# A prologue ordered by need, a planner over all steps, and eight products that nobody reads

## The chip, the cores and the metric

The kernel runs on one core of a Trainium2 chip. Its engines are TensorE (PE, products and transpositions), VectorE (DVE), ScalarE (ACT), GpSimd (POOL) and SyncE (SP, which issues most DMAs). Each engine runs its own instruction list in order; semaphores tie the lists together. The metric is device time in microseconds (us) of one execution; the median over the timed runs counts.

## The reference

A block with adaptive layer norm on x of shape (2, 1024, 128), all in fp32:

```python
mod = (silu(c) @ wmod).reshape(2, 6, 1, 128)          # sa, ca, ga, sb, cb, gb; ga, gb kept at 0.25 or more in size
h = layernorm(x) * (1 + ca) + sa
q, k, v = split(h @ c_attn_w.T + b)                   # 16 heads of 8
q, k, v = q @ q2l_w.T + b, k @ kv2l_w.T + b, v @ kv2l_w.T + b     # latent 32 per head
q, k = rope(q), rope(k);  q = q @ wqk_w.T + b
y = softmax(causal(q @ k.T / sqrt(32))) @ v @ l2o_w.T + b
x = x + ga * (y @ cproj_w.T + b)
h = layernorm(x) * (1 + cb) + sb
s = h @ w_router                                      # the upper half of the 1024 tokens of each batch by s:
x = x + gb * (h + [s in upper half] * sigmoid(s) * (gelu(h @ W1 + b1) @ W2 + b2))
```

## The kernel before, in words

**Units.** Four heads of one batch are a unit; there are 8 (`NU`), all with the same work, and 12 steps (`NC`) per unit. `HALVES = [1, 0]`: the queries 512 to 1023 are phase 0 (8 steps), the queries 0 to 511 phase 1 (4 steps). A step is one block of 128 keys against 512 queries: PE computes scores for two pairs of heads (line 1143), ACT takes the exponentials (490) into a ring of three buffers (`probs`), GpSimd zeroes what the causal mask cuts off (671), and two steps later PE sums the values (1157) in one PSUM bank.

**Row maxima.** Ahead of that, each unit's rows need their maxima. 38 pieces (`MAXES`, `NM`), 27 for phase 0 and 11 for phase 1, each a product of queries and keys (1118, on the diagonal with a mask, 1122) that DVE reduces (825). At a phase's end DVE forms the negative maxima (`row_minima`, 835 to 840), PE transposes them (`turn`, 1131), ACT copies them out and sends them by a DMA as two more rows of the stacked queries, against ones in the keys, so that the score product subtracts the maximum.

**Preparation.** The latent projections of a unit are 8 products (`proj`, 1098), ACT copies them out with their bias (466), GpSimd rotates them (628, 630; for unit 0 DVE, 950, 953), PE maps q (`wqk`, 1104), and q and k are split into a high and a low part (ACT 474, 482; DVE 817; GpSimd 637). SP stores the parts to the DRAM tensor `operands` (356, 358) and loads them back in the shape that the products want (`load_keys` 364, `load_first_queries` 369; later queries from ACT's queue): 1.5 MB each way for each half of a unit. The projections read `s8`, which SP loads (336) from the DRAM tensor `q8_scratch`; for unit 0 straight from the tile `q8`, which lies in `stack[1]`. The scratch is stored in two DMAs of 2 MB (344).

**Order.** While unit t runs its scores, unit t+1's maxima and unit t+2's preparation are set between them by `plan(t)`, which shares the maxima over the steps in proportion to an estimate of ACT's work. Before unit 0 stands a stretch t = -1 of 12 steps with unit 0's 38 maxima and unit 1's preparation. The maxima of unit t+1 begin at step 1, the turn of phase 0 stands at a step's end, that of phase 1 at the end of step 11. Products other than scores and values go round the PSUM banks 4, 5, 7, and PE waits with the next until the bank's reader is done.

**Late work.** `LATE` puts the output projection, second norm, router and MLP of token blocks 0 and 1 (batch 0) into units 6 and 7; `TAIL` is the list behind the last unit, for blocks 3 and 2 (`ORDER`). yT is a transposition of y, x1 the projection and the residual, z the normalisation (a square root of ACT with a table load), zT and router the transposition and scores, compare and rank the choice of tokens (DVE compares, 64 products of one column), f1, gelu, f2 the MLP, fin the last sum. GpSimd's `residual` forms `gb * h + x` in three passes.

## Time and profile before

| | |
|---|---|
| timed runs | 485.22 us median of 3 (483.4 to 485.34) |
| profiled execution | 481.89 us, of it the span 480.0 us |
| busy, share of the span | PE 84%, DVE 65%, ACT 56%, GpSimd 41%; PE weight loads 48% |
| mean granted clock of PE | 0.911 of 2.4 GHz |
| unit 0's first row-max product | 59.7 us |
| unit 0's first scores | 98.4 us |
| units 1 to 5 | 40.0 us each |

Times of rows are us from the span's start. A row of the timeline has start, length, engine, line, operation, output and inputs, count, and in square brackets how long the engine sat idle before it and which instruction ended that. "PEclk" is the granted clock as a share of 2.4 GHz, so 0.50 is 1.2 GHz. A 128x512 product of fp32 operands appears as two records. Busy time is the time that an engine executes; register, semaphore and DMA-issuing instructions are left out of it.

### The profile page before, as it was taken

Reading aid. Unit: us, or ns where it says so; the run is one execution under the profiler, and the core shown is the slowest. Engines: PE = TensorE matmul, PEld = TensorE weight load, DVE = VectorE, ACT = ScalarE, POOL = GpSimd, SP = SyncE. Lnnn points to the kernel's source line nnn. Section 1 sums busy time; section 2 is a strip of 40 time slices with the busy share of each in tenths; the row PEclk is TensorE's granted clock in tenths of the full one; section 3 lists DMA queues with packets and bytes.
Section 4 is the critical chain, followed back from the end, with each engine's and each line's share of the span. In section 5 each row is a group of like instructions: output and inputs, shape, how many; then the busy total and the mean of one; then the engine's idle time right before and its main releaser. Section 6 shows DMA issues by size and latency. Waiting matters only on the chain.

```text
span 480.0 us, 7033 instructions
## 1 busy us (share of the span) xinstructions
PE 400.8 (84%) x2354; PEld 232.4 (48%) x2354; DVE 310.7 (65%) x671; ACT 267.0 (56%) x398; POOL 196.3 (41%) x184
## 2 busy tenths in 40 slices
PE   0884097759999999999999999999799798897595
PEld 0641064435555555455555555555454454375355
DVE  6786178926775875785787587578467841713766
ACT  2354025337657666666865766666654657823370
POOL 8000063435456377566745637556302110116600
PEclk9995555958999999999999999999999979999588
DMA  8159993693476379178547637914830000000011
GB/s 277 71 167 382 258 263 92 224 269 100 132 243 156 132 199 262 68 195 256 146 131 241 158 131 199 262 69 128 256 81 1 1 3 1 1 1 0 1 44 46
DMA packets 25890, 67.80 MB, mean 141 GB/s; under 512 B 2272, under 2 KB 7040, under 8 KB 22624
## 3 DMA queue, kind: packets, MB, share of 16 engines
q1 hardware_dynamic: 23376, 56.25, 39.0%
q10 hardware_dynamic: 2480, 11.11, 8.9%
q8 instruction: 20, 0.33, 0.3%
q14 instruction: 14, 0.11, 0.1%
HBM read 34.84 MB, written 30.41 MB: 136 GB/s over the span
## 4 chain that ended last, share of the span: by engine, by line
PE 54%; DMA 15%; DVE 13%; ACT 6%; issue 5%; POOL 3%; SPq 2%; ACTq 1%; DVEq 0%
PE ps L1118 14%; DMA stack<-operands 12%; PE ps L1157 10%; PE ps L1143 9%; DVE pm L825 4%; PE ps L1104 4%; ACT probs L490 3%; PE ps L1216 3%; PE ps L1207 3%; PE ps L1098 2%; PE ps L1122 2%; POOL parts L637 2%; DMA xs<-in_x 1%; PE ps L1195 1%; DMA s<-stack 1%
## 5 line engine op out<-in xcount | busy, mean ns | idle before, releaser
L825 DVE TENSOR_REDUCE pm<-ps 128x1 f32<-128x512 f32 (+3 forms) x304 | 192.1, 659 | 92.1 <-PE ps L1122 69.9
L490 ACT ACTIVATE probs<-ps 128x1024 f32<-128x1024 f32 (+1 forms) x192 | 152.0, 811 | 80.6 <-PE ps L1143 80.0
L1118 PE MATMUL ps<-stack 96*128 96x512 f32 (+3 forms) x384 | 140.4, 414 | 30.6 <-DMA stack<-operands 21.3
L1143 PE MATMUL ps<-stack 128*128 128x512 f32 (+3 forms) x384 | 116.6, 389 | 2.4 <-ACT probs L490 2.0
L1118 PEld LDWEIGHTS ps<-stack 96*128 96x128 f32 x384 | 72.1, 203 | 94.9 <-issue 77.3
L628 POOL TENSOR_TENSOR rope<-rope,tables 128x512 f32<-128x512 f32 x56 | 71.0, 1277 | 99.7 <-ACT rope L466 99.7
L671 POOL TENSOR_SCALAR_AFFINE_SELECT probs<-probs 128x512 f32<-128x512 f32 x64 | 40.6, 635 | 150.4 <-ACT probs L490 150.4
L1157 PE MATMUL ps<-probs,vu 128*32 128x512 f32 (+3 forms) x768 | 82.4, 502 | 5.0 <-ACT oc L521 5.0
L1143 PEld LDWEIGHTS ps<-stack 128*128 128x128 f32 x384 | 68.1, 197 | 17.9 <-issue 8.5
L466 ACT ACTIVATE rope<-ps,consts 128x512 f32<-128x512 f32 x64 | 43.3, 686 | 32.7 <-PE ps L1098 32.4
L1122 PE MATMUL ps<-maskb,identb 128*128 128x128 bf16 (+2 forms) x176 | 47.6, 270 | 0.0
L630 POOL TENSOR_TENSOR rope<-rope 128x512 f32<-128x512 f32 x28 | 35.7, 1275 | 2.2
L1098 PE MATMUL ps<-s,wsplit 96*128 96x512 f32 x64 | 32.7, 524 | 0.7 <-DMA s<-stack 0.7
L1122 PEld LDWEIGHTS ps<-maskb,identb 128*128 128x128 bf16 x176 | 18.1, 103 | 25.3 <-issue 19.5
L1157 PEld LDWEIGHTS ps<-probs,vu 128*32 128x32 f32 x768 | 15.5, 108 | 22.9 <-issue 10.5
L1104 PE MATMUL ps<-rope,weights 128*128 128x512 f32 x32 | 21.0, 744 | 5.5 <-DVE rope L953 5.5
L817 DVE SCALAR_TENSOR_TENSOR parts<-ps,bqk,parts 128x512 fp32r<-128x512 f32 x16 | 12.0, 750 | 14.6 <-ACT parts L474 14.6
L637 POOL TENSOR_TENSOR parts<-rope,parts 128x512 fp32r<-128x512 f32 x14 | 17.9, 1275 | 3.3 <-ACT parts L482 3.3
L1098 PEld LDWEIGHTS ps<-s,wsplit 96*128 96x128 f32 x64 | 14.4, 226 | 7.7 <-issue 6.8
L474 ACT ACTIVATE parts<-ps,bqk 128x512 fp32r<-128x512 f32 x16 | 11.0, 687 | 12.4 <-PE ps L1104 11.9
L860 DVE RECIPROCAL recd<-ps 128x16 f32<-128x16 f32 x16 | 4.0, 251 | 21.1 <-PE ps L1166 21.1
L1207 PE MATMUL ps<-late,weights 128*128 128x512 f32 x32 | 16.1, 649 | 0.4 <-ACT parts L556 0.4
(134 smaller groups left out, 371.9 us busy)
## 6 DMA issues: line engine op xcount, KB each, us to landing
operands<-parts SPq DMA_DIRECT2D x32, 512.0 KB, 2.8
stack<-operands SPq DMA_DIRECT2D x20, 768.0 KB, 9.2
stack<-operands ACTq DMA_DIRECT2D x12, 768.0 KB, 7.6
operands<-parts SPq DMA_DIRECT2D x32, 256.0 KB, 3.3
s<-q_scratch SPq DMA_DIRECT2D x21, 256.0 KB, 4.4
q_scratch<-stack SPq DMA_DIRECT2D x2, 2048.0 KB, 9.5
xs<-in_x SPq DMA_DIRECT2D x4, 256.0 KB, 7.1
tables<-in_tables SPq DMA_DIRECT2D x1, 1024.0 KB, 10.2
```

Source lines behind the costliest of these rows:

```text
L466: nc.scalar.activation(rope[:, rot, rope_at(u, a, half)], ps[:, prep_bank(u, "proj", n), :], ACT.Identity, bias=bias).then_inc(proj_ev, 1)
L490: nc.scalar.activation(probs[:, c % RING, 2 * pair:2 * pair + 2, 0:w], E[pair][:, :, 0:w], ACT.Exp).then_inc(exp_done, 1)
L628: nc.gpsimd.tensor_tensor(r, r, table[:, n:n + 512], ALU.mult).then_inc(rope_step, 1)
L630: nc.gpsimd.tensor_tensor(rope[:, 0, n:n + 512], rope[:, 0, n:n + 512], rope[:, 1, n:n + 512], ALU.add).then_inc(rope_done, 1)
L671: nc.gpsimd.affine_select(out=p, in_=p, compare_op=ALU.is_ge, fill=0.0, base=0, pattern=[[0, G], [1, 128]], channel_multiplier=-1).then_in ...
L825: nc.vector.tensor_reduce(pm[v % 2][:, i // 4, i % 4, j:j + heads, part], ps[:, work(t, "max", m), 0:heads * w].rearrange("p (j n) -> p j ...
L1098: mm(bank_free("proj", n, u, bank=prep_bank(u, "proj", n)), wsplit[:, 2 * a + rot, :], s8[:, a, 512 * half:512 * half + 512], start=True, ...
L1104: mm(bank_free("wqk", ph, u, bank=prep_bank(u, "wqk", ph)), wqk, rope[:, 0, rope_at(u, 0, half)], start=True, stop=True).then_inc(wqk_mm, 1)
L1118: ins = mm(bank[:, j, :], st[0:SR, 0, i // 4, j0 + j, 128 * (i % 4):128 * (i % 4) + 128], st[0:SR, 1, part, j0 + j, 0:w], start=True, stop ...
L1122: ins = mm(bank[:, :, w - 128:w], identb[:], maskb[:].rearrange("p (o n) -> p o n", o=1).to_broadcast([128, heads, 128]), start=False, sto ...
L1143: ins = mm(E[pair][:, n, 0:w], st[:, 1, k // 4, j, 128 * (k % 4):128 * (k % 4) + 128], st[:, 0, q, j, off:512], start=True, stop=True)
L1157: ins = mm(O[32 * j:32 * j + 32, off:512], vu[t % 2][:, k, j, :], probs[:, c % RING, j, 0:w], start=(k == 0), stop=(c in LAST), skip_group ...
```

## The change

1. **SP.** `s8` of unit 0 is loaded by halves (`load_first_s8`), and `q8_scratch` is stored by blocks of 512 tokens (`store_q8`, 1 MB each); the stores of blocks 2 and 3 stand behind unit 0's operand loads. The keys of half 0 are staged and loaded before its queries. The 1 MB copy between the two stacks' lower rows, and the memset that fed it, are gone; scores read 98 rows of the stacks and not 128.
2. **Prologue on PE, ACT, DVE.** Blocks 0 to 2 are projected, then unit 0's latent projections, then block 3. DVE reads unit 0's projections from PSUM (bias and table in one instruction), without ACT's copy. The gate arithmetic is GpSimd's (17 small instructions), and stands at its start. The output map stands in front of the maxima.
3. **Eight products that nobody reads** (`warm`, `ones` by `tables`, 128x512 in fp32): two ahead of unit 0's first projection, one ahead of its q map, five ahead of its first row-max product.
4. **Plan.** `plan()` runs over all 96 steps. Unit 0's maxima 0 to 30 stand in a list `PRE`, with unit 1's preparation set between them; maxima 31 to 37 go to unit 0's steps 0 to 2, unit 1's 38 to its steps 3 to 11. A turn stands in the step after its last maximum, behind the second scores and ahead of the values; so that of phase 1 falls into step 0 of the next unit.
5. **Late work.** yT and x1 of blocks 0 and 1 stand at steps 0 to 3 of unit 6, their two square roots are one instruction at step 6. rank 0, fin 0 and fin 1 move from the tail into unit 7. In the tail x is added by PE into x1's bank (8 products by the identity), the norm reads that bank, the residual is 8 products by a diagonal matrix of `gb` into the same bank, f1 and gelu are interleaved by product, and a square root that nobody reads loads the table early. In unit 7 GpSimd forms the residual of blocks 0 and 1 behind zT.

The core of the diff:

```diff
+NM_PRE = NM_END[0] + 4
+MAX_AT = {0: (0, 2), 1: (3, NC - 1), **{v: (NC * (v - 1) + 1, NC * v - 1) for v in range(2, NU)}}
+BEHIND = {4: [("rows", 0, 0)], 6: [("proj", 0, 1), ("proj", 1, 1)], 8: [("rows", 1, 0), ("proj", 2, 1)],
+          9: [("proj", 3, 1)], 10: [("rows", 2, 0)], 12: [("wo", 0, 0)], 16: [("wqk", 0, 1)], 17: [("proj", 4, 1)],
+          18: [("proj", 5, 1)], 22: [("wqk", 1, 1)], 23: [("proj", 6, 1)], 24: [("proj", 7, 1)],
+          NM_END[0] - 1: [("turn", 0, 0)]}
+PRE = [x for m in range(NM_PRE) for x in [("max", m, 0)] + BEHIND.get(m, [])]
...
-            nc.gpsimd.memset(stack[0][SR:128].bitcast(F32), 0.0).then_inc(tails, 1)
-            pool.wait_ge(tails, 1)
-            nc.gpsimd.memset(stack[0][SR:SR + 2, 1].bitcast(F32), 1.0).then_inc(tails, 1)
+            nc.gpsimd.memset(stack[0][SR:SR + 2, 1].bitcast(F32), 1.0).then_inc(key_ones, 1)
...
+                    nc.vector.scalar_tensor_tensor(out=rope_tile(0, a, half, rot), in0=ps[:, BANK["proj", i, 0], :],
+                                                   scalar=cols[:, QB + 2 * a + rot:QB + 2 * a + rot + 1],
+                                                   in1=table[:, 512 * half:512 * half + 512], op0=ALU.add,
+                                                   op1=ALU.mult).then_inc(first_ev, 1)
...
+            def warm(n, bank):
+                tile = bank_free("warm", 0, 0, bank=bank)
+                for _ in range(n):
+                    mm(tile, ones[:], tables[:, 0:512], start=True, stop=True, skip_group_check=True)
...
+                elif kind == "z" and k != 1:
+                    both = 2 if k == 0 else 1
+                    act.wait_ge(stats2, 4 * (k + both))
+                    q = slice(4 * i, 4 * (i + both))
+                    nc.scalar.activation(std[:, q], mv[:, q, 1], ACT.Sqrt, bias=epsc[:, 0:1]).then_inc(std2, both)
...
+                    if k >= 2:
+                        for n in range(4):
+                            mm(bank[:, 128 * n:128 * n + 128], ident, xs[:, 4 * i + n, :], start=(n == 0), stop=False,
+                               skip_group_check=True)
```

SP's list around unit 0's operands, from the first stores and loads on (`operands` is the staging tensor, `q_scratch` the scratch). Before:

```order
8 L344 DMA q_scratch<-stack 512x1x1024
9 L344 DMA q_scratch<-stack 512x1x1024 [waits qkL_done,qkH_done]
10 L356 DMA operands<-parts 128x2x512 [waits qL_done,qH_done]
11 L358 DMA operands<-parts 128x512
12 L356 DMA operands<-parts 128x2x512 [waits kL_done,kH_done]
13 L358 DMA operands<-parts 128x512
14 L336 DMA s<-q_scratch 32x2x1024 [waits proj_mm,q8_out0]
15 L336 DMA s<-q_scratch 32x2x1024 x2
16 L369 DMA stack<-operands 96x2048 [waits q_staged1]
17 L364 DMA stack<-operands 96x2048 [waits k_staged1]
```

Now:

```order
8 L359 DMA q_scratch<-stack 512x1x512 [waits qkL_done,qkH_done]
9 L345 DMA s<-stack 32x2x512 [waits qkL_done,qkH_done]
10 L345 DMA s<-stack 32x2x512 x2
11 L359 DMA q_scratch<-stack 512x1x512 [waits qkL_done,qkH_done]
12 L370 DMA operands<-parts 128x2x512 [waits qL_done,qH_done]
13 L372 DMA operands<-parts 128x512
14 L370 DMA operands<-parts 128x2x512 [waits kL_done,kH_done]
15 L372 DMA operands<-parts 128x512
16 L383 DMA stack<-operands 96x2048 [waits q_staged1]
17 L378 DMA stack<-operands 96x2048 [waits k_staged1]
```

Two stores of half the size stand ahead of the staging; the other two come at rows 26, behind the last load of unit 0. `s8` of unit 1 moved behind the first two loads.

PE's list from unit 0's projections to its first row-max product. Before, the maxima follow the projections directly:

```order
14 L1098 MATMUL ps<-s,wsplit 128x512 x4
15 L1104 MATMUL ps<-rope,weights 128x512
16 L1098 MATMUL ps<-s,wsplit 128x512 x2
17 L1104 MATMUL ps<-rope,weights 128x512
18 L1098 MATMUL ps<-s,wsplit 128x512 x2
19 L1118 MATMUL ps<-stack 128x128 x4
```

Now (1098 is `warm`, 1178 the projections, 1184 the q map, 1086 and 1090 block 3, 1101 to 1105 the value map):

```order
12 L1098 MATMUL ps<-tables,ones 128x512 x2
13 L1178 MATMUL ps<-s,wsplit 128x512 x4
14 L1098 MATMUL ps<-tables,ones 128x512
15 L1184 MATMUL ps<-rope,weights 128x512
16 L1178 MATMUL ps<-s,wsplit 128x512 x4
17 L1086 MATMUL ps<-probs,extra 128x512 x2
18 L1090 MATMUL ps<-extra,probs 128x128 x4
19 L1184 MATMUL ps<-ynat,weights 128x512
20 L1101 MATMUL ps<-extra 128x128
21 L1103 MATMUL ps<-extra 128x1
22 L1105 MATMUL ps<-yb,weights 128x1
23 L1098 MATMUL ps<-tables,ones 128x512 x5
```

The five products stand behind row 22, which waits for DVE, and ahead of the first maximum.

## Rows read from the trace of the kernel before

**Rows 1.** Stages: from:to, length, busy and count of five engines, PEclk, DMA share, GB/s.

```profile
34.00:60.00 26.00, 7.20 (x14) 3.24 (x14) 11.21 (x19) 7.24 (x12) 0.00 (x0) 0.54 0.97 327
59.70:84.50 24.80, 22.10 (x58) 13.90 (x59) 19.34 (x38) 9.94 (x22) 12.28 (x10) 0.51 0.71 185
84.50:95.30 10.80, 8.88 (x40) 5.39 (x38) 10.47 (x22) 3.57 (x7) 5.37 (x5) 1.00 0.65 206
98.40:144.00 45.60, 40.60 (x217) 23.83 (x218) 28.16 (x49) 27.94 (x39) 22.52 (x22) 0.86 0.63 179
264.00:304.00 40.00, 38.29 (x238) 21.30 (x237) 28.33 (x52) 27.09 (x40) 22.60 (x23) 1.00 0.61 179
344.00:392.20 48.20, 41.17 (x250) 23.58 (x250) 32.39 (x78) 26.76 (x36) 5.04 (x9) 0.93 0.17 41
392.20:437.90 45.70, 41.04 (x274) 22.97 (x270) 12.82 (x37) 29.42 (x42) 5.92 (x10) 1.00 0.01 2
437.90:480.00 42.10, 29.63 (x259) 20.64 (x256) 28.27 (x85) 14.09 (x21) 14.71 (x12) 0.79 0.09 26
```

**Rows 2.** Timeline, 7 to 12 us, GpSimd and DVE.

```profile
7.79 3.51 POOL L618 MEMSET stack<- 2x4096 f32 x1
...
9.25 2.07 DVE L730 TENSOR_SCALAR sig<-sig 128x2 f32<-128x2 f32 x1
```

**Rows 3.** Timeline, 26 to 62 us, SP's queue and PE.

```profile
27.29 2.20 SPq L336 DMA_DIRECT2D s<-stack  x3
...
33.94 1.16 PE L1098 MATMUL ps<-s,wsplit 96*128 96x512 f32 x4 [0.68 <-DMA s<-stack]
...
37.31 2.07 PE L1104 MATMUL ps<-rope,weights 128*128 128x512 f32 x2 [2.20 <-DVE rope L953]
...
49.09 0.42 SPq L364 DMA_DIRECT2D stack<-operands  x1
...
59.73 1.08 PE L1118 MATMUL ps<-stack 96*128 96x128 f32 x4 [13.26 <-DMA stack<-operands]
```

**Rows 4.** The page: a costly group (count, busy, mean ns, idle), then DMA issues.

```profile
L628 POOL TENSOR_TENSOR rope<-rope,tables 128x512 f32<-128x512 f32 x56 | 71.0, 1277 | 99.7 <-ACT rope L466 99.7
...
stack<-operands SPq DMA_DIRECT2D x20, 768.0 KB, 9.2
...
q_scratch<-stack SPq DMA_DIRECT2D x2, 2048.0 KB, 9.5
```

**Rows 5.** Timeline, 66 to 100 us.

```profile
82.56 1.65 PE L1050 MATMUL ps<-extra,ones 128*128 128x512 f32 x2
...
84.48 5.05 DVE L825 TENSOR_REDUCE pm<-ps 128x1 f32<-128x512 f32 x8 [0.30 <-PE ps L1118]
...
90.84 1.25 ACTq L513 DMA_DIRECT2D stack<-nmT  x1
...
93.73 0.47 PE L1118 MATMUL ps<-stack 96*128 96x512 f32 x1
...
98.39 1.19 PE L1143 MATMUL ps<-stack 128*128 128x512 f32 x2 [0.39 <-ACT nmT L507]
```

**Rows 6.** Timeline, 104 to 112 us, PE.

```profile
104.75 1.12 PE L1118 MATMUL ps<-stack 96*128 96x128 f32 x4 [3.46 <-DMA stack<-operands]
```

**Rows 7.** Timeline, 211 to 227 us, PE.

```profile
213.47 0.28 PE L1131 MATMUL ps<-consts,nms 128*32 128x128 f32 x1 [0.55 <-DVE nms L840]
```

**Rows 8.** Timeline, 376 to 393 us.

```profile
380.22 1.28 ACT L490 ACT_TABLE_LOAD   x1
...
383.15 0.41 PE L1118 MATMUL ps<-stack 96*128 96x384 f32 x1 [2.24 <-DVE pm L825]
```

**Rows 9.** PE by line from 441.9 to 443.7, then timeline from 461.

```profile
L1224 PE MATMUL ps<-onesb,rope 128*128 128x1 bf16 x32 | 1.7, 164 | 0.8 <-DVE xs L920 0.8
...
465.55 7.31 PE L1216 MATMUL ps<-w2g,parts 128*128 128x128 f32 x64
...
474.75 2.19 DVE L940 SCALAR_TENSOR_TENSOR late<-late,wsel,extra 128x128 f32<-128x128 f32 x8
```

More of the change, by code:

```diff
@@ L95 @@
+JOBS = {(NC * (u - 2) + c, p): (*work, u) for u in range(2, NU) for (c, p), work in PREP.items()}
 ROPE_STEP = {1: (0, 1), 2: (0, 0), 3: (1, 1), 5: (1, 0)}
@@ L97 @@
 KL_STEP = {6: 1, 8: 0}
-STEP_COST, COPY_COST, HIGH_COST, JOB_COST, LATE_COST, BEFORE_COST, MAX_COST = 400, 600, 600, 650, 800, 2000, 90
-def plan(t):
-    prep, first = t + 2 < NU, FIRST_MAX if t >= 0 else 0
-    act = [(G * w + STEP_COST + COPY_COST * (c in COPY_STEP) if t >= 0 else BEFORE_COST) +
-           HIGH_COST * (c in KH_STEP and prep) +
-           JOB_COST * sum(JOBS.get((c, p), ("norm", 0))[0] != "norm" and prep for p in range(2)) +
-           LATE_COST * len(LATE.get((t, c), ())) for c, (_, _, _, _, w) in enumerate(CHUNKS)]
-    cost = [max_width(i, part) * n + MAX_COST for _, i, part, _, n in MAXES]
-    steps, m, at, phases = [], 0, 0, 0
-    for c in range(NC):
-        mine = []
-        while m < NM and c >= first and at + cost[m] / 2 < sum(cost) * sum(act[first:c + 1]) / sum(act[first:]):
-            at += cost[m]
-            mine.append(("max", m))
-            m += 1
-        order = []
-        for left, rest in ((4, [("scores", 0)]), (3, [JOBS.get((c, 0)), ("scores", 1)]),
-                           (2, [("values", 0)]), (1, [JOBS.get((c, 1))])):
+NM_PRE = NM_END[0] + 4
@@ new lines, with plan, act_cost @@
+MAX_AT = {0: (0, 2), 1: (3, NC - 1), **{v: (NC * (v - 1) + 1, NC * v - 1) for v in range(2, NU)}}
+STEP_COST, COPY_COST, HIGH_COST, JOB_COST, LATE_COST, MAX_COST = 400, 600, 600, 650, 800, 90
+SQRT_COST = 2600
+COPY_STEP = [(LAST[ph] + LAG + 1) % NC for ph in range(2)]
+def plan():
+    def act_cost(g):
+        t, c = divmod(g, NC)
+        return (G * CHUNKS[c][4] + STEP_COST + COPY_COST * (c in COPY_STEP) + HIGH_COST * (c in KH_STEP and t + 2 < NU) +
+                JOB_COST * sum((g, p) in JOBS for p in range(2)) + sum(LATE_COST + SQRT_COST * (x == ("z", 0)) for x in LATE.get((t, c), ())))
+    maxes, turns = {}, {}
+    for v, (first, last) in MAX_AT.items():
+        items = list(range(NM_PRE if v == 0 else 0, NM))
+        cost = [max_width(i, part) * n + MAX_COST for _, i, part, _, n in MAXES]
+        act = [act_cost(g) for g in range(first, last + 1)]
+        at, total = 0, sum(cost[m] for m in items)
+        for g in range(first, last + 1):
+            while items and (g == last or at + cost[items[0]] / 2 < total * sum(act[:g - first + 1]) / sum(act)):
+                m = items.pop(0)
+                at += cost[m]
+                maxes.setdefault(g, []).append(("max", m, v))
+                if m + 1 in NM_END:
+                    turns.setdefault(g + 1, []).append(("turn", NM_END.index(m + 1), v))
+    steps = []
+    for g in range(NC * NU):
+        t, c = divmod(g, NC)
+        mine, order = list(maxes.get(g, ())), []
+        norm = [("norm", 1, t - 1)] if c == 3 and t else [("norm", 0, t)] if c == NC - 1 else []
+        for left, rest in ((4, [("scores", 0, t)]), (3, [JOBS.get((g, 0))] + [("scores", 1, t)]),
+                           (2, turns.get(g, []) + [("values", 0, t)]), (1, [JOBS.get((g, 1))] + norm)):
@@ L734, in _ @@
             normalise_first(1)
+            for i in range(2, QD):
+                dve.wait_ge(x_in[i], 16)
+                norm_stats(i, stats)
             dve.wait_ge(mod_mm, 1)
@@ new lines, in _ @@
+            transposes(0)
+            modulation()
+            pe.wait_ge(qkv_in, 16)
+            for i in range(3):
+                transposes(i + 1)
+                project_block(i)
+            pe.wait_ge(wsplit_done, 4)
+            warm(2, BANK["proj", 0, 0])
+            for n in FIRST_PROJ[:4]:
+                project(0, n)
+            warm(1, BANK["wqk", 0, 0])
+            map_q(0, 0)
+            for n in FIRST_PROJ[4:]:
+                project(0, n)
+            project_block(3)
@@ new lines, in _ @@
+            map_q(0, 1)
+            value_map()
+            pe.wait_ge(memsets, 9)
+            for kind, n, u in PRE:
+                if kind == "max":
+                    if n == 0:
+                        warm(5, BANK[kind, n, u])
+                    max_scores(u, n)
+                elif kind == "turn":
+                    turn(u, n)
+                elif kind == "wqk":
+                    map_q(u, n)
+                elif kind == "rows":
+                    rows(n)
+                elif kind == "wo":
+                    output_map()
+                else:
+                    project(u, n)
```

746 lines of the change are left out of this document (399 added, 347 removed).

## Prediction

> **What bounds the kernel now.** I read the page's 40 slices first. TensorE (PE) is at 9 tenths from slice 11 to slice 29, so there the kernel is bound by PE; on both sides of that the slices are ragged and the clock row shows 5 and 8, so time lies there. A table by stage makes it exact [rows 1]. A unit (four heads of one batch) takes 40.0 us in the middle with PE busy 38.3 of them at a granted clock of 1.00: no edit of order can win much there. But unit 0's scores begin only at 98.39 [rows 5], unit 0 itself takes 45.6, unit 6 48.2, and 42.1 us follow the last value product. Cut at the scores' starts, the execution is 98.4 + 45.6 + 5 x 40.0 + 48.2 + 45.7 + 42.1 = 480.0 us.
>
> Why 98.4? The timeline shows PE idle for 13.26 us before unit 0's first row-max product at 59.73, ended by the load of the operands [rows 3]. The DMA engines were busy 0.97 of 34 to 60 at 327 GB/s [rows 1]: two stores of 2 MB each to the scratch tensor, 9.5 us to land [rows 4], went into the queue before the 1.5 MB that unit 0 stages and the 1.5 MB that it loads back. In that idle time the clock fell to 1.2 GHz (0.54 of full over the stretch, 0.51 over the next 24.8 us, where PE is busy 22.1) [rows 1]. When it is back at 2.4 GHz (84.5 to 95.3), VectorE (DVE) is busy 10.47 of 10.8 and is the bound: eight row maxima in 5.05 us, 0.63 each [rows 1, 5].
>
> **The change, part by part, as a sum of stages.** The profiled execution took 481.89 us for its span of 480.0; the median of the three timed runs is 485.22, 3.3 above it. I work with the span and take the difference off the median.
>
> *To unit 0's first row-max product (59.73 now).* The GpSimd memset over 32 partitions, and the 3.51 us one behind it, leave the way of DVE: its 128x2 instruction at 9.25 took 2.07 us for two elements a lane and ended at 11.32, when the memset of 7.79 did (11.30) [rows 2]; it heads the chain to the modulation, and all of it but some 0.2 goes, 1.9 us. The Trainium skill ("SBUF — State Buffer", SBUF: two separate sides) calls the port pair that DVE and GpSimd share an exclusive lock that is held for a whole instruction. By that rule the trace agrees, and the change's own new GpSimd work, 17 small gate instructions, could hold DVE up in the same place; the sum with it is one microsecond or two less gain. I keep 1.9, bounds 0 and 2.1. The loads of the split q and k (three, from 27.29, used at 33.94 [rows 3]) are half as large for the half that is wanted first but queue behind a 1 MB store: +1.1 gain, bounds -2.4 (1 MB at half of the 9.5 us of 2 MB, less the time since its issue) to +3. So projections at about 31. From there to the q map is 33.94 to 37.31, 3.4 us, with a ScalarE (ACT) copy, two products and an add; now DVE reads PSUM itself: 2.7. Map, q parts and k parts then are ready near 37.5. Now the keys' load is issued at 49.09 and the product waits for it until 59.73, 10.6 us behind the full queue [rows 3]; with it empty I take 3.5 us to stage and 8 for the two loads (9.2 is the page's median for one amid others [rows 4]): landed at 49. The stores' second half comes behind these loads. But the changed DVE order has to end its prologue first: rotations of both halves, the parts of q, block 3's low parts, output map and constant, nearly 10 us of instructions behind 37.5 plus two waits for products, 50. PE waits at the output constant's second product for DVE (49), and only then do five products that nobody reads come in PE's order, ahead of max 0. One such product, 128x512 in fp32, takes 1.65 us at 1.2 GHz [rows 5]; at 2.4 half of that. Five cost 8.3 at the low level, 4.1 at the high one; I take one or two slow and the rest fast, 5.4. First max product: 54.4, **5.3 saved**; bounds 49.5 to 60.
>
> *To unit 0's first scores (38.7 us now, 59.73 to 98.39).* Only 31 of the 38 maxima stand ahead of the scores and the turn of phase 0 follows max 26 at once. DVE: 27 x 0.63 = 17.0, two q parts 1.5, gated output map 0.5, row minima 0.75, about 1.2 of waits: 21. Then the transposition, its copy, a DMA issue of 1.25 [rows 5] and its landing: 3.2, against which maxima 27 to 30 run. With 1 us for the start: 25.3, **13.4 saved**. The gate arithmetic that stands between those maxima now is GpSimd's. This holds if PE is at 2.4 GHz. If it is not, the stretch at 0.51 is the nearest row: PE busy 22.1 of 24.8 for some 20 maxima and half of the other products [rows 1]; 31 maxima would take some 33 us.
>
> *Unit 0 (45.6 now).* The 3.46 us wait for unit 1's keys at 104.75 [rows 6] goes if they land before step 3. Their path: GpSimd's twelve rotations at 1.28 [rows 4], first after max 6 (about 60), last near 77, two low parts to 80, then 1.3 of issues and 9.2 for a load [rows 4]: 90.5. Step 3 begins three steps of 3.4 after 79.7: 90. So the wait is 0, bounds 0 to 4. Seven maxima are added, 0.47 each on PE at most [rows 5], some overlapped: +2.8. The turn moves: -0.5 (next paragraph). 44.4, **1.2 saved**, bounds -3 to +4. I leave the half clock at its start (before: 12 us of it) as it is.
>
> *Units 1 to 5.* The orders are the same row by row but for the turn. PE waits 0.55 at it in each unit for DVE [rows 7]; in the new order it stands one step later, when DVE is done, behind the second scores and ahead of the values. **2.5 saved** (5 x 0.5), bounds -5 to +3.
>
> *Unit 6 (48.2).* Output projection of blocks 0 and 1 moves from steps 6 to 8 to steps 0 to 3, where nothing is prepared for a later unit, and the two square roots become one. Now each costs a table load there and one back (1.28 each [rows 8]); two of the four go, 2.6 of ACT. PE idled 2.24 us for DVE behind that [rows 8], and from 384 on the clock was low: the last 8 us of the unit show 8.2 us of busy PE that do at the full clock some 4.8. I take **5.0 saved**, bounds 1 (clock still lost) to 7. By the Trainium skill ("ScalarE: Activation LUTs", What ACT_TABLE_LOAD costs) a switch costs a drain besides the load, 2.66 in all, which would give 5.3 for the two; the trace shows the next instruction 0.02 us behind the load, so by the row it is 2.6.
>
> *Unit 7 (45.7).* The 64 products of the first rank move in from the tail: behind step 9; in the tail they take 1.7 (two interleaved groups of 32, 1.7 each [rows 9]); part of it fills waits for ACT. **1.2 lost**, bounds 0 to 2.5.
>
> *Tail (42.1).* The rank's 1.7 goes; x is added by 8 products into PSUM instead of by DVE, the square root's table is loaded early (1.28), and GpSimd's residuals become 8 products. The second compare gets its scores about 4 us earlier, but PE's list (router, f1, res, f2, rank, f2) is then the bound, and it now ends with an f2 of 3.7 us (half of 7.31) behind the rank and four final instructions of 0.27 [rows 9]. **2.0 saved**, bounds -1 to +6.
>
> Sum: 5.3 + 13.4 + 1.2 + 2.5 + 5.0 - 1.2 + 2.0 = 28.2. Profiled execution 481.89 - 28.2 = 453.7; against the median 485.22 - 28.2 = **457.0 us**.
>
> **Rivals.**
> - *The clock stays low.* For: in the trace the clock stayed at 1.2 GHz for 24.8 us although PE was busy 22.1 of them [rows 1], and five products are few. Against: 40 us units run at 1.00 with PE no busier than 0.96, and the products leave no gaps between them. It gives the products 8.3 instead of 5.4 and the next stretch 33 instead of 25.3: +10.6, 467.6.
> - *More than forecast.* Clock kept at 2.4 GHz also at unit 0's start and in the tail, where 0.79 was granted [rows 1]: 42.1 x 0.21 x 2 at most is 17 us of low clock, of which PE bound a third. 4 to 9 us more: 448 to 453; taken as 450.
> - *The loads come no earlier.* The change doesn't do what it says if the two 1 MB stores ahead of unit 0's staging hold the queue as before. Against: 4 MB took 34 to 50, 2 MB that start 2 us earlier end near 34. It would leave 59.7 as the start: +5.3, 462; inside the range.
> - *Slower.* The turn now stands ahead of the values in its step. If DVE is behind with the maxima there, PE waits for the minima with the values queued behind it, those hold the ring of three probability buffers, and ACT's exponentials stop too. For: DVE is at 28.3 of 40 us and unit 0 now packs 38 maxima in nine steps. Against: 0.55 us of wait today with one step less of slack. It beats the gain from 28.2 / 7 = 4.0 us a unit on; at 5 it gives 492.
>
> **How the numbers follow.** Forecast (450 to 464, the loads' rival among it) 0.63; low clock (464 to 474) 0.18; more than forecast (443 to 450) 0.12; slower 0.05; the rest, near no change, 0.02. The range 448 to 470 leaves out the slower case and the far ends of the two others, about 0.2. Half a percent (2.4 us) is about what a measurement of this kernel can tell from no change: faster by more than that 0.93, within it 0.02, slower 0.05.
>
> **What would show it.** In the changed profile: the first row-max product at 50 to 60 behind the five products of 128x512 and not behind a DMA; PEclk at 9 in the slices of 55 to 78; DVE busy there at over 0.9; first scores at 77 to 84; no wait for operands above 2 us in unit 0's step 3; no wait of PE at the transposition of minima in units 1 to 5 and 39.5 us per unit; one pair of table loads in unit 6, its length 42 to 45; the last value product near 411. It is wrong if unit 0's scores come after 88, if a middle unit is not between 39 and 41, or if the tail is under 36 us.

## The result: 464.9 us, ratio 0.961, and where the time went

The changed kernel takes 464.94 us in the median of four runs (463.99 to 469.51); the kernel before took 485.14 beside it (483.4 to 485.34). The ratio is 0.961 with a 95% interval of 0.954 to 0.968: 20.2 us faster. Forecast were 457.0 us and 448 to 470. The profiled execution took 463.99 us, span 462.1, 17.9 less than before; the forecast was 28.2 less. So the direction and the range held and the size missed by about a third, and the miss lies mostly in one stage. Now and then an execution falls into a slower state, at a lower granted clock and over 1.5% above the fastest of its kernel: the medians here are over all runs, the ratios leave the slow ones out, and the profiled executions of two experiments (unit 1's preparation earlier, unit 6 undone) were slow ones.

The changed kernel by stage. The cuts are its first row-max product, the first scores of units 0, 1, 6 and 7, and the last value product; columns as in [rows 1].

```profile
0.00:54.43 54.43, 33.98 (x111) 19.98 (x111) 34.60 (x109) 19.62 (x37) 8.64 (x22) 0.87 0.71 218
54.43:86.73 32.30, 25.13 (x82) 13.38 (x80) 21.68 (x38) 9.60 (x16) 18.93 (x15) 0.85 0.73 234
86.73:131.44 44.71, 43.70 (x230) 24.69 (x230) 31.99 (x58) 27.28 (x39) 24.94 (x23) 0.88 0.78 216
131.44:330.65 199.21, 192.06 (x1180) 106.13 (x1181) 142.76 (x255) 135.81 (x200) 120.64 (x114) 1.00 0.59 174
330.65:373.14 42.49, 38.27 (x251) 22.32 (x250) 31.96 (x78) 23.86 (x33) 5.12 (x9) 1.00 0.19 45
373.14:424.67 51.53, 45.55 (x333) 25.72 (x331) 17.15 (x51) 29.51 (x42) 12.55 (x15) 0.94 0.04 12
424.67:462.10 37.43, 28.76 (x229) 21.97 (x228) 20.17 (x72) 14.41 (x22) 0.00 (x0) 0.95 0.05 14
```

In the kernel before, the first scores of units 1, 6 and 7 stand at 143.77, 343.99 and 392.21, and the last step's values at 437.49 (the cuts of [rows 1] lie within 0.5 us of these):

```profile
143.77 0.71 PE L1143 MATMUL ps<-stack 128*128 128x512 f32 x2
```

Against the forecast:

| stage | before | after | saved | forecast |
|---|---|---|---|---|
| to the first row-max product | 59.73 | 54.43 | 5.3 | 5.3 |
| from there to unit 0's scores | 38.66 | 32.30 | 6.4 | 13.4 |
| unit 0 | 45.38 | 44.71 | 0.7 | 1.2 |
| units 1 to 5 | 200.22 | 199.21 | 1.0 | 2.5 |
| unit 6 | 48.22 | 42.49 | 5.7 | 5.0 |
| unit 7 and what follows | 87.79 | 88.96 | -1.2 | 0.8 |
| sum | 480.0 | 462.1 | 17.9 | 28.2 |

The granted clock in the 40 slices of its page (11.55 us each) is low where [rows 1] had it low, but much shorter.

```profile
PEclk9997798579999999999999999999999999997998
```

The stretch that missed, in its timeline:

```profile
47.88 7.11 PE L1098 MATMUL ps<-tables,ones 128*128 128x512 f32 x10
54.43 0.96 PE L1198 MATMUL ps<-stack 96*128 96x128 f32 x4
...
55.66 2.81 DVE L870 TENSOR_REDUCE pm<-ps 128x4 f32<-128x512 f32 x5 [6.98 <-PE ps L1202]
...
59.55 0.71 PE L1178 MATMUL ps<-s,wsplit 96*128 96x512 f32 x2 [0.22 <-ACT bc L576]
...
63.14 0.69 DVE L870 TENSOR_REDUCE pm<-ps 128x1 f32<-128x512 f32 x1 [0.98 <-PE ps L1202]
...
79.00 1.91 SPq L353 DMA_DIRECT2D s<-q_scratch  x3
...
82.05 1.25 ACTq L509 DMA_DIRECT2D stack<-nmT  x1
...
86.18 0.66 PE L1198 MATMUL ps<-stack 96*128 96x384 f32 x1 [1.42 <-DMA stack<-nmT]
```

The reader is to see four things. The first row-max product stands behind the unread products, not behind a DMA ([rows 3] had 13.26 us there). DVE was idle for 6.98 us ahead of it: the products took the time in which it could have begun. Then PE waits for a bank that ACT has still to copy, and DVE in turn for PE (five such idle times of 0.46 to 0.98 us from 59 to 66, 3.4 in sum). And the row of minima, 16 KB, issued at 82.05 on ACT's queue, is waited for until 86.18 (the trace has its last semaphore event at 85.62, 3.6 us behind the issue), with three loads issued on SP's queue at 79.00 beside it. Those three are 256 KB each and belong to unit 2.

### The profile page after: what moved, and what is told of

Its sections match the earlier page's. It is cut to its first block, busy times and chain, and to the rows that moved or that the text cites. A ratio compares the mean times of both kernels' runs of the same rounds, so it can differ in the third digit from the quotient of the medians.

```text
span 462.1 us, 7187 instructions
## 1 busy us (share of the span) xinstructions
PE 407.4 (88%) x2402; PEld 234.2 (51%) x2402; DVE 300.3 (65%) x658; ACT 260.1 (56%) x389; POOL 190.8 (41%) x195
## 4 chain that ended last, share of the span: by engine, by line
PE 66%; DVE 11%; ACT 8%; issue 5%; DMA 4%; POOL 2%; SPq 2%; ACTq 1%; DVEq 0%; POOLq 0%
PE ps L1198 17%; PE ps L1237 15%; PE ps L1223 13%; PE ps L1184 4%; PE ps L1313 3%; PE ps L1202 3%; PE ps L1178 3%; DVE pm L870 3%; ACT probs L487 2%; ACT rope L464 2%; PE ps L1098 2%; PE ps L1253 1%; DMA xs<-in_x 1%; PE ps L1246 1%; DMA stack<-operands 1%
## 5 line engine op out<-in xcount | busy, mean ns | idle before, releaser
L1198 PE MATMUL ps<-stack 96*128 96x512 f32 (+3 forms) x384 | 136.2, 400 | 13.0 <-DVE pm L870 3.1
L1223 PE MATMUL ps<-stack 98*128 98x512 f32 (+3 forms) x384 | 114.7, 389 | 1.6 <-ACT probs L487 1.4
L1198 PEld LDWEIGHTS ps<-stack 96*128 96x128 f32 x384 | 69.0, 195 | 80.1 <-issue 74.5
L1223 PEld LDWEIGHTS ps<-stack 98*128 98x128 f32 x384 | 67.3, 198 | 17.5 <-issue 7.5
L464 ACT ACTIVATE rope<-ps,consts 128x512 f32<-128x512 f32 x56 | 38.3, 685 | 19.5 <-PE ps L1178 14.3
L1202 PE MATMUL ps<-maskb,identb 128*128 128x128 bf16 (+2 forms) x176 | 46.3, 263 | 0.0
L1178 PE MATMUL ps<-s,wsplit 96*128 96x512 f32 x64 | 30.0, 486 | 3.7 <-DMA s<-stack 2.9
L1184 PE MATMUL ps<-rope,weights 128*128 128x512 f32 x30 | 18.7, 708 | 0.5 <-DVE rope L1006 0.3
L659 POOL TENSOR_TENSOR parts<-rope,parts 128x512 fp32r<-128x512 f32 x14 | 17.9, 1282 | 0.5 <-ACT parts L479 0.5
L1313 PEld LDWEIGHTS ps<-w2g,parts 128*128 128x128 f32 x128 | 16.3, 209 | 1.7 <-issue 1.7
```

Source lines behind the costliest of these rows:

```text
L464: nc.scalar.activation(rope_tile(u, a, half, rot), ps[:, BANK["proj", n, u], :], ACT.Identity, bias=bias).then_inc(proj_ev, 1)
L1178: mm(bank_free("proj", n, u), wsplit[:, 2 * a + rot, :], s8[:, a, 512 * half:512 * half + 512], start=True, stop=True).then_inc(proj_mm, 1)
L1184: mm(bank_free("wqk", ph, u), wqk, rope_tile(u, 0, half, 0), start=True, stop=True).then_inc(wqk_mm, 1)
L1198: ins = mm(bank[:, j, :], st[0:SR, 0, i // 4, j0 + j, 128 * (i % 4):128 * (i % 4) + 128], st[0:SR, 1, part, j0 + j, 0:w], start=(j == 0), ...
L1202: ins = mm(bank[:, :, w - 128:w], identb[:], maskb[:].rearrange("p (o n) -> p o n", o=1).to_broadcast([128, heads, 128]), start=False, sto ...
L1223: ins = mm(E[pair][:, n, 0:w], st[0:SR + 2, 1, k // 4, j, 128 * (k % 4):128 * (k % 4) + 128], st[0:SR + 2, 0, q, j, off:512], start=True, ...
```

## Experiments

All times of places are from profiled executions. A ratio is against the kernel before, timed beside it. In the profiled executions of all experiments but the last, the first block of x reached DVE later than in the changed kernel, whatever had been edited: the 128x2 instruction behind it begins at 10.4 to 11.0 us and not at 9.16. A place counted from the span's start carries these 1.3 to 1.9 us; the length of a stage does not.

**Without the eight products.** `warm(...)` removed in all three places.

> The changed kernel without any of its eight products that nobody reads. Changed kernel: 464.9 us, first row-max product at 54.43, unit 0's scores at 86.7. Theory A (the products buy clock): the first row-max product comes near 48.5, but the granted clock of the stretch up to the scores falls from 0.85 to 0.5-0.6, the stretch grows from 32 to 38-42 us, scores at 87-90, total 465 to 469. Theory B (the products are only a delay in TensorE's line): VectorE stood idle for 6.98 us before its first maximum, so the stretch keeps its 32 us, scores at 80-81, total 459 to 460.

Measured: 464.81 us, ratio 0.963 (0.958 to 0.968), unit 0's scores at 86.81. Windows of 4 us, the granted clock third from the end, of the changed kernel:

```profile
48.00:52.00 4.00, 4.00 (x6) 1.71 (x6) 0.58 (x3) 3.48 (x12) 0.00 (x0) 0.50 1.03 334
52.00:56.00 4.00, 4.00 (x16) 2.20 (x14) 0.34 (x1) 1.62 (x3) 0.00 (x0) 0.87 1.03 229
56.00:60.00 4.00, 3.41 (x15) 1.84 (x14) 3.40 (x7) 0.59 (x1) 0.00 (x0) 1.00 0.87 280
```

The same windows of the kernel without the products, and its first row-max product in the timeline:

```profile
48.00:52.00 4.00, 0.59 (x2) 0.50 (x2) 1.68 (x8) 1.76 (x6) 0.00 (x0) 0.50 0.94 264
52.00:56.00 4.00, 3.46 (x14) 2.90 (x14) 1.88 (x3) 3.36 (x9) 0.00 (x0) 0.50 1.08 297
56.00:60.00 4.00, 4.00 (x10) 1.99 (x9) 2.19 (x5) 0.67 (x2) 0.00 (x0) 0.51 0.97 250
```

```profile
52.54 1.09 PE L1198 MATMUL ps<-stack 96*128 96x128 f32 x4 [2.80 <-DMA stack<-operands]
```

Both theories are half right. The products do bring the clock back, near 53 and not near 60. But the maxima then start 1.9 us later, and at the scores nothing is left of either. It is rather less than nothing: in this execution the x block was 1.7 us late, and the three others that had it late, with three banks, the eight products and no memset, have their scores at 87.56 to 88.40. They also hide that the operands land at 50.9 to 52.5 and not at 49.

**Without the five ahead of the first row-max product.** `if n == 0: warm(5, ...)` removed.

> The changed kernel without the five products ahead of row-max product 0, with the three ahead of the projections and the q map kept. Theory A (the five buy clock): first row-max product near 48, low clock behind it, total 464 to 468. Theory B (delay only): scores 6 us earlier, total 459. If this kernel and the one without all eight are equal, the three early ones do nothing.

Measured: 467.66 us, ratio 0.968 (0.962 to 0.975); first row-max product at 50.93 behind a wait of 2.25 us for its operands, scores at 84.85, but unit 0 1.6 us longer (46.3, clock 0.85). The total lies in theory A's range and the scores, 1.9 us sooner, between the two. The totals of the three kernels lie within their scatter (463.2 to 470.0): the five are worth nothing that these runs can tell.

**Seven banks for the work ahead of the scores.**

```diff
+WIDE, NARROW = (4, 5, 7, 0, 1, 2, 3), 6
+BANK.update({x: WIDE[n % 7] for n, x in enumerate([y for y in PRE if y != ("turn", 0, 0)][:-NARROW])})
```

> The changed kernel with seven PSUM banks (4, 5, 7, 0, 1, 2, 3) in turn instead of three for the work between the row maxima before unit 0's scores, the last six of them in three banks as before. Theory R (the 7 us by which the forecast of this stretch was short are the three banks: a product of other work holds a bank until ScalarE has copied it, and the row maxima behind it are late): the idle times of VectorE behind row-max products between 58 and 66 us (3.4 us in sum) go, scores 3 to 5 us earlier, total 460 to 462. Theory O (the order of TensorE's list and its clock, not the banks): scores within 1 us of 86.7, total 464 to 466.

Measured: 463.52 us, ratio 0.960 (0.954 to 0.965), scores at 82.95, 3.8 us sooner. DVE was busy 3.88, 3.12, 4.00 and 4.00 of each 4 us from 56 to 72. So the three banks were the main part of the miss: the minima are ready 20.7 us behind the first row-max product instead of 26.9. Theory R's total (460 to 462) did not come in the median, though its marks did, and by the ratios this kernel can't be told from the changed one. Behind the banks the other part grew: the loads for unit 2 now go out ahead of the row of minima.

```profile
74.84 2.59 SPq L355 DMA_DIRECT2D s<-q_scratch  x3
...
76.33 1.25 ACTq L511 DMA_DIRECT2D stack<-nmT  x1
...
82.40 0.66 PE L1200 MATMUL ps<-stack 96*128 96x384 f32 x1 [3.36 <-DMA stack<-nmT]
```

6.1 us from issue to use for 16 KB (5.5 to its last semaphore event). That it went out on another engine's queue did not help it. The Trainium skill ("DMA: Bandwidth & Descriptors", Issuing engines are not separate DMA queues) says that transfers issued by any engine run on the same 16 DMA engines and interleave; by that rule the trace agrees.

**The memset back.** GpSimd clears 32 partitions at the start again.

> The changed kernel with the GpSimd memset over 32 partitions put back ahead of its other one. Theory P (the memset held VectorE's first 128x2 instruction up, 2.07 us before and 0.14 after): that instruction takes about 2 us again, the first modulation product is 1.9 us later and all behind it too: total 466 to 467. Rival: what waits there is the vector of c or the x blocks, and the time stays at 464.5 to 465.5.

Measured: 470.19 us, ratio 0.975 (0.968 to 0.982). The changed kernel's rows, this kernel's, and the one of a kernel without the memset (the first rank behind the last value product, below):

```profile
7.95 0.87 DVE L766 BATCH_NORM_STATS2 bst<-xs 128x6 f32<-128x128 f32 x4 [1.45 <-DMA xs<-in_x]
...
9.16 0.14 DVE L791 TENSOR_SCALAR sig<-sig 128x2 f32<-128x2 f32 x1
```

```profile
7.76 3.51 POOL L650 MEMSET stack<- 2x4096 f32 x1
...
9.39 0.87 DVE L771 BATCH_NORM_STATS2 bst<-xs 128x6 f32<-128x128 f32 x4 [2.83 <-DMA xs<-in_x]
...
10.59 0.70 DVE L796 TENSOR_SCALAR sig<-sig 128x2 f32<-128x2 f32 x1
```

```profile
10.66 0.14 DVE L790 TENSOR_SCALAR sig<-sig 128x2 f32<-128x2 f32 x1
```

The two-element instruction took 0.70 us and ended at 11.29, with the memset (11.27); the two DVE groups ahead of it, also under the memset, took their 0.87 and 0.38 us as ever. The Trainium skill ("SBUF — State Buffer", SBUF: two separate sides) lets whichever of GpSimd and a DVE instruction that uses the shared port pair starts first keep the pair for its whole instruction, while the other fully blocks, and by that rule the trace agrees. But of the 2.0 us by which DVE is later here than in the changed kernel, the memset makes only 0.57; the other 1.4 are the rival's, a longer wait for x (2.83 us and not 1.45), which the kernels without the memset have too. So scores at 88.39, 1.7 us later, say nothing of the memset. It costs what is left of it when DVE gets there: 1.9 us where x is early, as in the kernel before, 0.57 here. Nor is the rest of the 5 us the memset's: in this execution unit 2 took 46.33 us at a clock of 0.85 (below).

**The first rank behind the last value product.** `rank 0`, `fin 0` and `fin 1` moved from unit 7's steps 9 and 10 to `TAIL`.

> The changed kernel with the first rank and the first two sets of final instructions back behind the last value product, as before (ahead of the second block's yT and behind its z). Unit 7 and what follows its scores take 89.0 us in the changed kernel against 88.9 before. Theory A (the 64 products of the rank are what makes unit 7 51.5 us instead of 45): unit 7 gets 2 us or more shorter and the part behind it 1.7 longer, total within 1 us. Theory B (they cost more in unit 7 than in the tail, since the clock falls behind them): total 1 to 4 us less. Theory C (they fill waits for ScalarE there): total 1 to 2 us more.

Measured: 467.25 us, ratio 0.965 (0.956 to 0.975): none of the gain of theory B shows in the timed runs. In its profile the scores come 1.7 us late, where nothing was edited (x late, and 1.25 us more in the stretch at a clock of 0.72 against 0.85). Unit 7 and what follows take 85.1 us, 3.9 less than in the changed kernel:

```profile
376.32:424.01 47.69, 41.50 (x269) 23.09 (x267) 13.60 (x40) 29.29 (x42) 12.44 (x15) 1.00 0.01 1
424.01:461.40 37.39, 28.74 (x293) 21.99 (x292) 22.69 (x83) 14.21 (x22) 0.00 (x0) 1.00 0.10 29
```

Not by the work moved (the second part is as long as before), but by the clock: in the changed kernel it falls right behind the 64 products of one column, which stand from 414.4 to 416.

```profile
412.00:416.00 4.00, 4.00 (x90) 3.55 (x88) 1.29 (x2) 1.61 (x3) 0.64 (x1) 1.00 0.00 0
416.00:420.00 4.00, 2.98 (x21) 1.61 (x18) 2.94 (x11) 1.78 (x4) 0.75 (x1) 0.79 0.22 70
420.00:424.00 4.00, 4.00 (x23) 1.51 (x23) 0.55 (x2) 0.57 (x2) 0.64 (x1) 0.50 0.21 66
```

It holds over kernels: the profiled executions of the ten with the rank in unit 7 took 87.8 to 89.5 us for the two parts, of the three without it 85.1 each. Whether the 1.0 us wait for ACT behind the rank or the narrow products bring the clock down isn't told apart.

**One late store early.** `store_q8(2)` ahead of unit 0's staging.

> The changed kernel with one of the two late 1 MB stores issued ahead of unit 0's staging. Without the five products the first row-max product waited for its operands until 50.9 and 52.5. Theory Q (unit 0's loads are late by what stands ahead of them in the DMA queue): the loads land 3 to 5 us later, the first row-max product comes at 55 to 58 and is now ended by a DMA, total 466 to 468. Rival (the queue is empty by then and the staging is bound by the issues and the parts): first row-max product stays at 54.4 and the total at 464 to 466.

Measured: 467.75 us, ratio 0.971 (0.960 to 0.982); first row-max product at 53.91, not behind a DMA. The total is in theory Q's range, but the theory fell at its own mark. Yet the five products cover the loads up to 53.9, so the run only says that one more megabyte does not delay them past that; it doesn't say that the order of the stores is worth nothing. Scores at 87.56, clock 0.72 in the stretch.

**Seven banks, unit 2's loads held until the row has landed.** `if u == 1: sp.wait_ge(row_in[1], 16)` ahead of `load_s8(2)`.

> Seven banks ahead of the scores, and the three loads of unit 2's split q and k issued only when the row of minima has landed. With seven banks alone that 16 KB transfer was issued at 76.33 and landed at 82.40, with those loads issued at 74.84 beside it. Theory Q (the small transfer waits behind the loads): it lands 2.5 to 3.5 us after its issue, scores at 79.5 to 80.5, total 458.5 to 461. Rival (6 us is its own latency): scores stay at 83, total 462 to 464.

Measured: 466.4 us, ratio 0.965 (0.956 to 0.974). The two stages around the scores (windows), then where unit 0 waits (timeline):

```profile
54.87:79.87 25.00, 20.42 (x81) 12.31 (x80) 20.72 (x38) 9.61 (x17) 17.72 (x15) 0.86 0.73 240
79.87:129.02 49.15, 44.99 (x231) 25.09 (x230) 31.55 (x56) 27.41 (x39) 26.02 (x23) 0.83 0.78 226
```

```profile
84.90 0.80 PE L1182 MATMUL ps<-s,wsplit 96*128 96x512 f32 x1 [3.37 <-DMA s<-q_scratch]
```

The loads, which wait for the row, go out at 78.78, 2.5 us behind its issue at 76.30: with no load beside it that is its landing. The stretch is 25.00 us, near the 25.3 of the forecast, once its two unseen waits are out. And nothing is gained (theory Q had 458.5 to 461), because unit 0 takes 4.0 us more than with seven banks alone: PE now waits for the loads that were held back. The two transfers compete, and whichever is put first makes the other late.

**The same with six unread products more.** Two behind each of the maxima 24, 26 and 30.

> As the kernel with seven banks and late loads, with six more products that nobody reads: two behind row-max product 24, two behind 26 and two behind 30, where TensorE waits for VectorE and for the row of minima. Theory C (the clock falls to half because TensorE stands idle for some 7 of 14 us there, and unit 0's first 12 us then run at half): granted clock of unit 0 0.95 to 1.00 instead of 0.87, its length 41 to 43 instead of 45, total 455 to 458. Rival (six products of 0.83 us are too few or in the wrong place): unit 0 stays at 45, total 459 to 463.

Measured: 463.84 us, ratio 0.962 (0.954 to 0.970). The clock stayed at 1.00 from 76 to 84, through the first scores at 81.05, then fell to 0.85 and 0.50 when PE, waiting for the same loads, was busy 1.19 of 84 to 88. Unit 0: 49.1 us at 0.90, so theory C missed in it and in the total. The fill works until the next wait; it can't stand in for missing operands.

**Seven banks, unit 1's preparation earlier.** `BEHIND` with the projections behind maxima 2 to 5, 11, 12, 17, 18, the q maps behind 10 and 16, rows and output map behind 19 to 28.

> Seven banks ahead of the scores, and unit 1's preparation (projections, q maps) put 4 to 7 row maxima earlier in that stretch, the three rows of constants and the output map behind it. In the kernel with seven banks the small transfer of the minima waited behind the loads for unit 2 and the scores began at 82.95; with those loads held back scores began at 79.87, but unit 0 took 49.2 us, since TensorE then waited 3.37 us for them. Theory Q (both waits are one queue, and only earlier work empties it): loads for unit 2 issued near 70, row of minima landed 3 us after its issue, scores at 79 to 80.5, unit 0 44 to 46 us, total 458 to 461. Rival (GpSimd's twelve rotations, not the order of TensorE, set when the loads go out): loads still issued after 74, scores at 82 to 84, total 462 to 465.

Measured: 465.37 us, ratio 0.959 (0.953 to 0.965). Scores at 84.54 and the loads at 74.83: the rival's side, half a microsecond beyond its range for the scores, and not by its reason. GpSimd was early; SP issued the parts of unit 1's q only at 72.27, though in the next kernel, with the same order, they were ready at 66.6. SP's list stood at a wait for the late stores to land.

**All of it: early preparation, four unread products ahead of turn and scores, the rank in the tail.**

> The same, with four products that nobody reads ahead of the turn and of the scores, and the first rank and two sets of final instructions back behind the last value product. Theory C (clock): unit 0 at a granted clock above 0.95 and 41 to 43 us long, unit 7 with what follows 85 us instead of 89, total 451 to 456. Rival (the clock falls elsewhere, or the preparation of unit 1 and 2 is late and bounds unit 0): unit 0 stays at 45 to 49, total 457 to 462.

Measured: 463.88 us in the median of four (456.28 to 467.34), ratio 0.948 (0.940 to 0.957) from two of them; profiled 456.28, at the edge of theory C's 451 to 456. Clock 1.00 in unit 0 and 41.6 us for it, 85.1 for unit 7 and what follows, as theory C had it; scores still only at 84.71, 6.3 us behind the issue of the row of minima.

**Unit 6 undone.** yT and x1 back at steps 6 to 8, two square roots.

> The changed kernel with the late work of unit 6 back at steps 6 to 9 and two square roots instead of one, as before; the rest as changed. The forecast gave this part 5.0 us. Theory A (table loads and the wait for VectorE lie on TensorE's path and let the clock fall): unit 6 takes 47 to 48.5 us instead of 42.5, total 469 to 471. Rival (unit 6 got shorter for another reason, the shorter list of maxima or the turn): unit 6 stays below 45, total 465 to 467.

Measured: 475.32 us, ratio 0.981 (0.976 to 0.986), theory A's side and 4 us beyond its range. The unit takes 49.50 us instead of 42.49. Its timeline, and two windows of it:

```profile
371.43 1.28 ACT L549 ACT_TABLE_LOAD   x1
...
373.04 1.28 ACT L487 ACT_TABLE_LOAD   x1
...
378.32 0.64 PE L1198 MATMUL ps<-stack 96*128 96x384 f32 x1 [2.63 <-DVE pm L870]
...
380.28 1.28 ACT L549 ACT_TABLE_LOAD   x1 [0.68 <-ACT nmT L502]
...
381.89 1.28 ACT L487 ACT_TABLE_LOAD   x1
```

```profile
378.00:382.00 4.00, 3.68 (x18) 2.08 (x18) 2.31 (x6) 1.94 (x4) 0.00 (x0) 0.54 0.01 4
...
386.00:390.00 4.00, 4.00 (x21) 2.07 (x18) 1.23 (x4) 0.77 (x2) 1.46 (x2) 0.50 0.00 0
```

The same picture as [rows 8]: two pairs of table loads, PE waiting for DVE behind them, then half the clock to the unit's end. With the work at steps 0 to 3 there is one pair (358.92 and 360.54) and the clock stays at 1.00. 7.0 us in this pair of executions (two middle units of this one lost 4.5 us each besides, see below; 48.22 in the kernel before). The timed runs lie 10 us above the changed kernel's; what the 3 beyond the 7.0 are stays open.

**The wait on SP's queue moved too.** As "all of it", with

```diff
-            sp.wait_ge(q8_out[1], 32)
             for u in range(1, NU):
...
+                if u == 1:
+                    sp.wait_ge(q8_out[1], 32)
                 for half in HALVES:
```

and, in `BEHIND`, the q maps behind maxima 12 and 17, the four projections that follow them behind 13, 14, 18 and 19, two of the three rows behind 20 and 21.

> The kernel with seven banks, early preparation, four products that nobody reads ahead of turn and scores, and the first rank behind the last value product; its q maps one or two row maxima later (TensorE waited 1.53 us for GpSimd and VectorE 2.77 us for the first), and the wait for the two late stores moved on SyncE's queue from ahead of unit 1's staging to ahead of its first load (they share no tile with the staging). In the kernel without this move the parts of unit 1's q were ready at 66.6 and 70.9, but were issued only at 73.61, and the row of minima landed 6.3 us after its issue, behind the loads for unit 2 issued at 76.16. Theory Q (one wait on SyncE holds the whole chain): parts issued from 67 on, loads for unit 2 issued by 73, row of minima landed within 4 us, scores at 81 to 82.5, profiled time 451 to 454 if no middle unit loses clock; median of the timed runs 456 to 461. Rival (the loads then compete with the two stores and land no earlier): scores at 84 to 85, the same time as without the move, 456 profiled and 461 to 464 in the median.

Measured: 456.76 us in the median of six (453.23 to 462.6), ratio 0.944 (0.939 to 0.949), which does not overlap the changed kernel's; span 453.5. Its timeline, then the two stages around the scores:

```profile
64.63 0.38 SPq L371 DMA_DIRECT2D operands<-parts  x1
...
70.17 3.25 SPq L354 DMA_DIRECT2D s<-q_scratch  x3
...
76.80 1.25 ACTq L511 DMA_DIRECT2D stack<-nmT  x1
...
81.31 0.41 PE L1200 MATMUL ps<-stack 96*128 96x384 f32 x1 [0.42 <-issue]
```

```profile
54.03:81.60 27.57, 22.51 (x89) 12.24 (x88) 21.53 (x38) 9.22 (x17) 18.95 (x15) 1.00 0.86 282
81.60:124.48 42.88, 39.37 (x230) 22.05 (x230) 32.80 (x56) 26.59 (x39) 24.79 (x23) 1.00 0.79 219
```

Parts 9 us sooner than in the kernel two up, loads at 70.17, scores at 81.60 and a clock of 1.00 throughout both stages. Theory Q holds in its marks: the last semaphore event of the row of minima stands at 80.59, 3.8 us behind its issue. PE fills most of the time to its use with maxima and two unread products and stands idle for 0.42. Two things temper it. Of the 3.1 us by which the scores come sooner than two kernels up, 1 is the earlier first row-max product, in an execution with its x block early again; the stretch itself went from 29.67 to 27.57. And the profiled time is 456.53, not the 451 to 454 of the theory, though that was given for no middle unit losing clock and one took 41.95. By the ratios the last step can't be told from the one two up (0.939 to 0.949 and 0.940 to 0.957). Against the changed kernel this one is 8.2 us lower by the medians, and it is the lowest found.

## Why the prediction came out as it did

*To the first row-max product: 54.4 forecast, 54.43 measured.* Up to the projections the parts agree: the memset's 1.9 us in this pair of executions, and projections at 31.00. Behind them it is luck that the sum hits so well, as two misses cancel: PE stood at the output constant until 47.4 and not 49, and the products took 7.1 us and not 5.4, since three of the five ran at half clock. A third was hidden by them: "landed at 49". The kernels without the products show 50.9 and 52.5.

*To unit 0's first scores: 25.3 forecast, 32.3 measured. This is the step that failed*, and most of the 10.3 us that were missing. The term was worked out as DVE's own work plus "about 1.2 of waits" and 3.2 for the turn. DVE's busy time was right (21 forecast, 21.68). Unseen were, first, that its products share three banks with work that ACT copies out, shown by seven banks (32.30 to 28.06). Second, that the row of minima is not alone on the DMA engines: the loads beside it are there because the change made them early (28.06 to 25.00 without them). In the changed kernel itself the shares are not 4.2 and 3.1. The minima are ready 26.9 us into the stretch there and 20.7 with seven banks, held loads or not: 6.2 for the banks. From there to the scores it takes 5.4 us, with held loads 4.3: 1.1 for the transfer, which seven banks raise to 3.1 by letting the loads go first. The 25.00 that is left without the two is near the forecast's 25.3 partly by luck again: the turn took 4.3 and not 3.2, what stands ahead of it 20.7 and not 22. DVE at "over 0.9" holds for seven banks from 56 to 72 (0.94), not for that whole stretch (0.74), and in the changed kernel it was 0.67.

*Unit 0: 1.2 saved forecast, 0.7 measured.* The wait at step 3 went as said, and half the clock at its start stayed, as the forecast left it. With the clock held it takes 41.6 to 42.9.

*Units 1 to 5: 2.5 forecast, 1.0 measured.* No wait of PE for the minima any more, as forecast; 39.84 us each instead of 39.5. Some of the half microsecond came back one step on as small waits for ACT (0.17 for the copy of the minima, 0.45 to 0.74 for a rotation's copy). The slower rival (turn ahead of values) is out.

*Unit 6: 5.0 forecast, 5.7 measured,* 7.0 by undoing it, at the bound that was named. The mechanism of the forecast is the one in the rows.

*Unit 7: 1.2 lost forecast; tail: 2.0 saved.* Both are mis-sized: unit 7 lost 6.2 and the tail gained 5.1 by these cuts, of which a part is only the order of the last value products and the fourth transposition. The net of 0.8 saved became 1.2 lost, since in the profiles the move of the rank cost 3.9 through the clock, where I counted its products alone. Without it the two stages take 85.1 and would have saved 2.7.

*The rivals.* "The clock stays low" was wrong for the place it named (1.00 from 56 to 72) and right in kind: it fell at 72 to 76, behind 4 us in which PE was busy for 2.60. The banks are not the reason, as with seven it fell at 72 to 76 too, behind 2.74 of 4 us. Nor does the clock look like a third term of the 7.0: with seven banks and a clock of 0.84 the minima are ready 20.7 us into the stretch, in the last kernel, at 1.00, 22.1. "The loads come no earlier" is out: they came 7 to 9 us earlier.

## What to carry over

When a long stretch is bound by one engine, list also what else uses the buffers between it and its producer: an item that a third engine must copy out holds a place in the ring as long as that copy is late. A small transfer that ends a critical chain should be issued into empty DMA engines; to hold the big one back only moves the wait, to make it earlier shortens it (3.8 us to land and not 5.5), and what keeps it late may be a wait on the issuing queue that concerns something else. Fillers that nobody reads lift the clock but are paid for with the time they take: they are worth it just where the engine waits anyway, and only if no other wait follows. And before a place in a trace is put down to an edit, see whether the first load came at the same time in both.

## What the runs showed of the hardware

*A late microsecond costs nothing or five.* In some middle units PE waited at the first row-max product for a load, and then ran at half clock. Units 2 and 3 of the kernel with the memset back, timeline, and windows of unit 2:

```profile
177.62 0.97 PE L1203 MATMUL ps<-stack 96*128 96x128 f32 x4 [1.74 <-DMA stack<-operands]
...
223.28 0.66 PE L1203 MATMUL ps<-stack 96*128 96x128 f32 x4 [1.06 <-DMA stack<-operands]
```

```profile
174.00:178.00 4.00, 2.26 (x17) 1.10 (x15) 0.21 (x1) 3.08 (x5) 4.00 (x3) 0.98 1.01 229
178.00:182.00 4.00, 4.00 (x15) 3.34 (x15) 2.05 (x3) 1.57 (x3) 2.76 (x3) 0.50 0.74 178
```

Unit 2 took 46.33 us instead of 39.8, unit 3 with its 1.06 us of wait 39.83. Three such waits in the executions with unit 6 undone (1.30, 0.75) and with early preparation (1.15) went with 44.33, 44.35 and 44.19. But the length of the wait does not decide it. Of the 20 waits of a microsecond or more in units 1 to 5 of all profiles, those of 1.74, 1.30 and 1.15 cost 4.4 to 6.5 us, four of 1.20 to 1.61 cost 1.7 to 2.2, and behind the 13 others (up to 1.36) the unit took 39.8 to 40.1. What decides stays open. In the changed kernel's profiled execution a load of this kind was issued at 249.78 and used at 253.32 without a wait; the slack is about nothing, and was so in the kernel before (0.41 us of wait at 266.78). This could explain in part why the runs of one kernel lie up to 6 us apart, the longer ones at a lower mean clock (463.99 at 0.952, 469.51 at 0.942). For the timed runs, which have no trace, it is argued and not shown; a kernel with that load issued earlier was not tried.

*A 16-column cast of DVE ends with GpSimd's instruction.*

```profile
74.63 1.26 POOL L661 TENSOR_TENSOR parts<-rope,parts 128x512 fp32r<-128x512 f32 x1
...
74.98 0.94 DVE L885 CAST nms<-nm 128x16 fp32r<-128x16 f32 x1
```

In the last kernel the cast of the minima took 0.94 us instead of 0.18 (seven banks, loads held) or 0.28 (changed kernel) and ended at 75.92, with GpSimd's subtraction (75.89), on the chain to the scores. It looks like the memset's effect in another place; no run moved that subtraction.
